# Context rows loaded during the norm, and two kinds of stores waited for a phase later

## The diff under test

The first two groups of context rows are put on the list of loads ahead of the norm before the cross-attention, in layers 2 and 3; their tiles live from there on. The wait for the stores of the butterflies' matrices moves from the end of the feed-forward phase into the norm behind it, whose extent now also keeps their tiles. The wait for the store of the gate rows moves from the end of the gate phase to the expert phase, ahead of its loads of gate rows (and, in `experts_sum`, of biases); the store has a semaphore of the whole program, and its source tile lives through the experts.

```diff
-def layer_norm(core, src, dst, scale_shift=None, add=None, jobs=(), mc=KC, parts=None):
+def layer_norm(core, src, dst, scale_shift=None, add=None, jobs=(), mc=KC, parts=None, stores=None):
...
         load_pending(core, block, loaded)
+        if stores is not None:
+            @block.sync
+            def _(sp):
+                sp.wait_ge(*stores)
...
+def begin_rows(core, sb, ctx_rows, groups):
+    begun = [(sb(f"rows_early{g}", P, 4, 2, D), sb(f"last_early{g}", 4, D)) for g in range(groups)]
+    for g, (rows, last) in enumerate(begun):
+        core.pending += [(rows[:, :, :, :], ctx_rows[4 * g:4 * g + 4, 0:2 * P, :].rearrange("b (p c) f -> p b c f", c=2)),
+                         (last[:, :], ctx_rows[4 * g:4 * g + 4, 2 * P, :])]
+    return begun
...
-        rows_sb, last_sb = sb("rows", P, 4, 2, D, n=DEEP), sb("last", 4, D, n=DEEP)
+        rows_sb = [r for r, _ in begun] + sb("rows", P, 4, 2, D, n=DEEP - len(begun))
+        last_sb = [r for _, r in begun] + sb("last", 4, D, n=DEEP - len(begun))
...
+                if g >= len(begun):
                     sp.dma_start(rows_sb[g % DEEP][:, :, :, :], ...)
...
-                if n == 0:
-                    pe.wait_ge(rows_in[g % DEEP], START + 32 * (g // DEEP + 1))
+                if n == 0 and g >= len(begun):
+                    pe.wait_ge(rows_in[g % DEEP], START + 32 * (g // DEEP + (g % DEEP >= len(begun))))
...
-            sp.dma_start(gate_rows[0:E, :], gate_t[:, :]).then_inc(kept, 16)
-            sp.wait_ge(kept, START + 16 * (1 + shared))
+            sp.dma_start(gate_rows[0:E, :], gate_t[:, :]).then_inc(core.gates_kept, 16)
+            if shared:
+                sp.wait_ge(kept, START + 16 * shared)
...
+            sp.wait_ge(core.gates_kept, 16 * core.gate_stores)
             for j in range(2):
                 fetch_rest(j, j)
...
+            sp.wait_ge(core.gates_kept, 16 * core.gate_stores)
             for j in range(2):
                 fetch_gate(0, j, j)
...
-        queue.wait_ge(self.kept, 32)
...
-        mlp(core, xn, f1, fb1, f2, fb2, xn, aside=Butterflies(core, core.dram, scratch, q, o, mem))
-    layer_norm(core, xn, core.x, (g3, b3), add=core.x)
+        aside = Butterflies(core, core.dram, scratch, q, o, mem)
+        mlp(core, xn, f1, fb1, f2, fb2, xn, aside=aside)
+        layer_norm(core, xn, core.x, (g3, b3), add=core.x, stores=(aside.kept, 32))
...
+    begun = begin_rows(core, sb, d["ctx"], 2)
     layer_norm(core, core.x, xn)
...
+    begun = begin_rows(core, sb, d["ctx"], 2)
     layer_norm(core, core.x, xn, jobs=((wq, q, bq),))
```

More of the change, by code:

```diff
@@ L64, in __init__ @@
         self.eps = self.keep("eps", [P, 2])
+        self.gates_kept, self.gate_stores = ctx.enter_context(nc.semaphore("gates_kept")), 0
     def keep(self, name, shape, dt=F32):
@@ L1421, in _, with cross_single @@
             loop(dve, batch)
-def cross_single(core, q, out, ctx_rows, row_w, row_src, row_bias, phi=None, phi_w=None, tops=None, product=None):
+def begin_rows(core, sb, ctx_rows, groups):
[4 more added lines that the diff above has]
+    return begun
+def cross_single(core, q, out, ctx_rows, row_w, row_src, row_bias, phi=None, phi_w=None, tops=None, product=None,
+                 begun=()):
     nc = core.nc
@@ L1467, in _ @@
                     sp.wait_ge(result_ready, START + g - DEEP + 1)
[L1468 to L1471, removed]
+                if g >= len(begun):
+                    sp.dma_start(rows_sb[g % DEEP][:, :, :, :], ctx_rows[4 * g:4 * g + 4, 0:2 * P, :]
+                                 .rearrange("b (p c) f -> p b c f", c=2)).then_inc(rows_in[g % DEEP], 16)
+                    sp.dma_start(last_sb[g % DEEP][:, :], ctx_rows[4 * g:4 * g + 4, 2 * P, :])\
+                      .then_inc(rows_in[g % DEEP], 16)
                 if phi is not None:
@@ L1686, in _, with gates @@
                 take(g)
-def gates(core, x, parts, w, bias, gate_rows, experts, first, shared=0, aside=(), split=True):
+def gates(core, x, parts, w, bias, gate_rows, gate_t, experts, first, shared=0, aside=(), split=True):
     nc = core.nc
@@ L1697, in gates @@
     whole, high_w, low_w, sources = first
+    core.gate_stores += 1
     with ExitStack() as mem:
@@ L1702, in gates @@
         top, total, inv, best, lead = (sb(n, [P, NG]) for n in ("top", "total", "inv", "best", "lead"))
-        gate_t = sb("gate_t", [E, N])
         ones = sb("ones", [1, N])
@@ L3282, in l0_ffn @@
     tiles = expert_tiles(core, sb, "relu", 512)
+    gate_t = sb("gate_t", 8, N)
     with ExitStack() as mem:
@@ L3285, in l0_ffn @@
         layer_norm(core, core.x, xn, parts=parts)
-        gates(core, xn, parts, gw, gb, scratch["gates"], 8, (tiles[0], tiles[1][0], tiles[2][0], (d["L0_ffn_w1"], d["L0_ffn_w2"])),
+        gates(core, xn, parts, gw, gb, scratch["gates"], gate_t, 8, (tiles[0], tiles[1][0], tiles[2][0], (d["L0_ffn_w1"], d["L0_ffn_w2"])),
               split=False)
@@ L3329, in l1_ffn @@
     tiles = expert_tiles(core, sb, "plain")
-    gates(core, xn, parts, wg, bg, scratch["gates"], 8, (tiles[0], tiles[1][0], tiles[2][0], (d["L1_ffn_We"],)),
+    gate_t = sb("gate_t", 8, N)
+    gates(core, xn, parts, wg, bg, scratch["gates"], gate_t, 8, (tiles[0], tiles[1][0], tiles[2][0], (d["L1_ffn_We"],)),
           aside=(lambda: nc.gpsimd.memset(k[:, :, :], 0.0),
@@ L3347, in l2_xattn @@
                         for k in range(KC)])
-    cross_single(core, q, hat, d["ctx"], w_sim, xn, b_sim[:, 0:1], tops=tops, product=xn)
+    cross_single(core, q, hat, d["ctx"], w_sim, xn, b_sim[:, 0:1], tops=tops, product=xn, begun=begun)
     context_mean(core, xn, tops, mixed)
@@ L3391, in l3_xattn @@
     linear(core, wk, q, qk)
-    cross_single(core, qk, o, d["ctx"], bk, q, zero[:, 0:1], phi=d["fside"], phi_w=phi_w[:, 0:1])
+    cross_single(core, qk, o, d["ctx"], bk, q, zero[:, 0:1], phi=d["fside"], phi_w=phi_w[:, 0:1], begun=begun)
     linear(core, wv, o, core.x, bias=bv, kind="residual")
@@ L3417, in l3_ffn @@
     tiles = expert_tiles(core, sb, "glu", P)
+    gate_t = sb("gate_t", 16, N)
     layer_norm(core, core.x, xn, parts=parts)
     elementwise(core, lambda: nc.vector.memset(no_bias[:, :], 0.0))
-    gates(core, xn, parts, wr, no_bias, scratch["gates"], 16,
+    gates(core, xn, parts, wr, no_bias, scratch["gates"], gate_t, 16,
           (tiles[0], tiles[1][0], tiles[2][0], (d["L3_ffn_Wgu"], d["L3_ffn_Wd"])), shared=2, split=False)
```

## The computation

```python
x = x + _L0_ffn_ref(_layernorm(x, axis=-1), ...)     # top 2 of 8 experts, gates from a softmax
x = x + _L1_ffn_ref(_layernorm(x, axis=-1), ...)     # attention, then experts
x = x + _L2_xattn_ref(_layernorm(x, axis=-1), ctx_1024, ...)   # one head, keys = values = context rows
x = x + _L2_ffn_ref(_layernorm(x, axis=-1), ...)     # two butterfly transforms with 1024 features
x = x + _L3_xattn_ref(_layernorm(x, axis=-1), ctx_1024, ctx_1024, fside, ...)   # one head, additive term
x = x + _L3_ffn_ref(_layernorm(x, axis=-1), ...)     # top 2 of 16 experts and two shared ones
```

## Baseline

| what | value |
|---|---|
| time, median of 3 runs | 3521.78 us (3519.72 to 3522.91) |
| profiled execution: its own time, its span | 3525.05 us, 3523.3 us |
| TensorE matmul busy | 3009.6 us (85%) |
| VectorE busy | 1964.7 us (56%) |
| ScalarE busy | 1283.2 us (36%) |
| GpSimd busy | 459.3 us (13%) |
| DMA moved | 181.74 MB, mean 52 GB/s |
| granted TensorE clock, mean | 0.908 |

### Its profile

The page is one execution under the profiler, slowest core; times in us unless marked ns, Lnnn a source line. Parts: engine busy times, 40 slices in busy tenths (PEclk is TensorE's granted clock), DMA queues, the critical chain, the costliest instruction groups (busy, mean ns, idle before and its releaser), DMA issues. The chain is left out here.

```text
span 3523.3 us, 100253 instructions
## 1 busy us (share of the span) xinstructions
PE 3009.6 (85%) x41123; PEld 2139.8 (61%) x41123; DVE 1964.7 (56%) x3615; ACT 1283.2 (36%) x2421; POOL 459.3 (13%) x732
## 2 busy tenths in 40 slices
PE   7779998986689997999987859698897978887999
PEld 3357774434367785777755427363574647775887
DVE  3556665845545553788846659453432543325665
ACT  2346663121144442555524420240351432213333
POOL 2223330010000000333313420000000000000000
PEclk8889999986789998999996979798998989987999
DMA  2021113300121101111100002240001510002333
GB/s 72 2 71 52 52 49 110 106 17 15 16 73 48 48 24 48 46 45 45 45 10 15 2 15 106 73 133 9 25 1 62 164 55 2 3 2 66 114 122 101
DMA packets 125874, 181.74 MB, mean 52 GB/s; under 512 B 19666, under 2 KB 94738, under 8 KB 121490
## 3 DMA queue, kind: packets, MB, share of 16 engines
q1 hardware_dynamic: 125620, 178.02, 16.8%
HBM read 171.21 MB, written 4.68 MB: 50 GB/s over the span
## 5 line engine op out<-in xcount | busy, mean ns | idle before, releaser
L117 PE MATMUL banks<-x_high,w_high 128*128 128x512 f32 x800 | 318.6, 398 | 32.2 <-DVEq L2032 12.9
L272 POOL TENSOR_TENSOR diag<-sb_ident,rstd 128x512 f32<-128x512 f32 x68 | 70.8, 1041 | 1991.0 <-DVE rstd L309 1971.4
L117 PE MATMUL banks<-x_low,w_high 128*128 128x512 f32 x800 | 315.5, 394 | 0.0
L117 PE MATMUL banks<-x_high,w_low 128*128 128x512 f32 x800 | 315.2, 394 | 0.0
L108 DVE TENSOR_TENSOR h_low<-h,h_high 128x512 fp32r<-128x512 f32 x232 | 159.7, 692 | 187.7 <-ACT h L1958 109.7
L232 ACT ACTIVATE sq<-cen 128x1024 f32<-128x1024 f32 x68 | 71.9, 1057 | 432.5 <-DVE cen L279 432.5
L117 PEld LDWEIGHTS banks<-x_high,w_high 128*128 128x128 f32 x800 | 152.9, 191 | 74.8 <-DVE w_low L108 9.1
L117 PE MATMUL banks<-ctx_high,w_high 128*128 128x258 f32 x512 | 158.9, 310 | 36.4 <-DVE pt L1404 18.2
L117 PEld LDWEIGHTS banks<-x_high,w_low 128*128 128x128 f32 x800 | 152.5, 191 | 33.1
L117 PEld LDWEIGHTS banks<-x_low,w_high 128*128 128x128 f32 x800 | 153.0, 191 | 30.2
L1256 PE MATMUL banks<-sb_ident,p 128*128 128x128 f32 x1024 | 140.4, 281 | 32.7 <-DVE k_t L1365 17.5
(11 more groups left out here) (446 smaller groups left out, 7156.4 us busy)
## 6 DMA issues: line engine op xcount, KB each, us to landing
ctx<-in_ctx_t SPq DMA_DIRECT2D x128, 257.0 KB, 2.7
rows<-in_ctx SPq DMA_DIRECT2D x32, 1024.0 KB
gate<-scratch_gates SPq DMA_DIRECT2D x36, 512.0 KB, 4.2
gate<-scratch_gates SPq DMA_DIRECT2D x16, 1024.0 KB
w<-in_L_ffn_Wgu SPq DMA_DIRECT2D x36, 256.0 KB, 2.8
w<-in_L_ffn_w SPq DMA_DIRECT2D x16, 512.0 KB, 5.3
q<-in_L_ffn_up_weights SPq DMA_DIRECT2D x7, 1024.0 KB, 4.8
q<-in_L_ffn_down_weights SPq DMA_DIRECT2D x7, 1024.0 KB, 4.7
```

The source lines that it names most:

```text
L117: ins = pe.matmul(to, w, x, start=(n == 0), stop=(n == last))
L272: nc.gpsimd.tensor_tensor(diag[:, t % 2, :, :], bcast(core.ident[:, :], 4), bcast(rstd[:, 4 * t:4 * t + 4], P, 2), ALU.mult).then_inc(diag ...
```

## Forecast, written ahead of the run

It took the kernel as phases ending in all-engine barriers, with DMA waits there paid in full and TensorE bounding the long stages; 4 + 4.5 + 5 + 5.5 - 1 = 18 us off gave 3504 us, range 3497 to 3512.

## Timing with the edit

The edit saved 0.74% of the run time.

The changed kernel takes 3491.94 us (median of 8 runs, 3486.39 to 3509.51) against 3520.75 us for the kernel before (8 runs, 3513.84 to 3524.32). The ratio is 0.9926 with a 95% interval of 0.9909 to 0.9943: 26.1 us less, 20 to 32 by the interval. That is faster, and by more than forecast.

What follows compares the result with a forecast made beforehand.

Steps and rivals of the forecast that it cites:

- the stores of the matrices: End of the feed-forward phase: SyncE's 4.1 us wait for the down matrix's store is covered by the next norm; 4 us off.
- the gate rows: Gate phases: of 6.4 us waiting for three stores, 4.5 us come back, since the experts' gate loads still wait for them.
- the context rows: Start of two cross-attentions: waits of 5.45 us and 7.53 us for rows, of which about 5 and 5.5 us go.
- a longer norm: Second norm with row loads: rows land after the projections' old start, making them about 1 us late.
- the landing of two row groups: Second norm: last weight load issued at 2659.07, rows land near 2670, against projections begun at 2669.25; about 1 us late.
- The way to be slower: Row loads crowd out weights, both norms end some 8 us late, shifted stages stay longer at low clock; about 3532 us; slower 0.03.

Runs made afterwards that it cites:

- the kernel with too many products in the gaps: Kernel before, all waits kept, plus unread matrix products: 11 calls behind the last butterfly product, 7 at each one-head cross-attention's start; 3523.48 us against 3519.1, ratio 1.0014.

## Afterwards

### Why the prediction was wrong

The forecast was 18 us less: 4 for the stores of the matrices, 4.5 for the gate rows, 5 and 5.5 for the context rows, less 1 for a longer norm, with a range of 10 to 25 us under the 3521.78 us measured earlier. The medians moved by 28.8 us and the ratio gives 26.1. The direction and the places named for a gain were right. The step that failed is the worth of a closed gap: the sum counts the wait alone and leaves TensorE's clock in the width of the range, as something that may come back sooner or later. In the runs two of the closed gaps gave back speed too, 3.0 us in the norm behind the store and about 3.4 us in the second cross-attention, and two terms of the sum came out too small, 4 us against 7.4 and 9.5 us against 15.1.

**The main cause.** Waits ended, and with two of them the slow matmuls behind them. The three parts of the change, each made alone, took off 7.4 us (stores of the matrices), 15.1 us (context rows) and 4.2 us (gate rows), 26.7 us in sum, against 26.1 for all of it: the parts add up. Most of it is the waits themselves, 3.9 + 5.4 + 6.3 + 2.3 = 17.9 us in the traces of the parts; the part that the forecast lacked is largely the clock. The intervals of the parts are wide (3.9 to 11.3, 10.6 to 19.7 and 0 to 8 us), so it is the lengths of the phases that tell wait from clock: the feed-forward phase, the norm behind it and the two cross-attentions agree within 0.3 us between the traces whose kernels leave them alone. And with all waits kept and TensorE busy with unread products, behind the last butterfly product and at the start of both cross-attentions, the kernel took 3513.07 us against 3519.01, ratio 0.9985 (0.9976 to 0.9994): about 5 us came back with no wait shortened.

**The stores of the matrices, sized at 4 us, gave 7.4.** SyncE's wait for the store, 4.1 us, was rightly read, and the feed-forward phase that ended with it lost 3.9 us with this part alone. But the norm behind it went from 27.54 to 24.54 us: its first eight matmuls took 6.67 us behind a gap of 5.38 us and take 3.67 us behind one of 1.32. The granted clock (the share of the full 2.4 GHz at which TensorE was let run) was 0.55 over the 6.67 us and 1.00 over the 3.67, and 0.75 and 0.85 over the whole norm. This is the plainest case, since nothing in that norm but a wait was added, and the same 24.54 us came when the gap was filled with products and the wait kept. The Trainium skill, in "TensorE: Matmul & The Clock Gate", section "HAM oscillation — how this bites in real kernels", describes, for a loop of matmuls, a TensorE that falls back to half rate in waits for a DMA and starts the next products at that rate; this trace agrees, with 6.67 and 3.67 us.

**The context rows, sized at 5 + 5.5 - 1 = 9.5 us, gave 15.1.** Three things were off. The waits were 5.4 and 6.3 us (from the start of the phase to the first transpose, 5.56 and 6.44 us before and 0.16 in both after), 1.2 us more than taken. The 1 us that the second norm was to lose was not lost: it took 31.46 us in every trace. The step that failed there is the landing of two row groups, put some 11 us behind the issue of the last weight load, after another pair of 1 MB loads, of which the second took 9.7 us. SyncE's last wait of 6.8 us, behind an issue that ended at 2634.75, puts the landing at 2641.55, 7.6 us after the second row load and 9.0 us after the last weight load were issued, and so about 1.1 us ahead of the projections. The rest, about 3.4 us, is the clock's, nearly all in the second use: behind the first transpose that phase took 114.97 us before, 112.16 with the whole change and 111.02 with the rows alone, at granted clocks of 0.92, 0.95 and 0.96, with TensorE busy for 109.49, 106.04 and 104.71 us. Loads that are further ahead do not explain it: behind the first transpose no idle time of TensorE over 0.15 us ends with a load in any of these traces, and with the wait kept and the gap filled with products the same phase lost 3.5 us. In the first use 5.05 us of idle time remain ahead of the phase, the first transposes still run at 0.50, and the part behind the first transpose took 110.90 us before, 110.96 with the rows alone and 109.29 with the whole change: no sure gain. With unread products in that gap it took 109.75 and 106.71 us in two traces (0.95 and 0.98, against 0.94 before), so 1 to 4 us may lie there still.

**The gate rows, sized at 4.5 of 6.4 us, are not contradicted.** Alone they gave 4.2 us, with an interval from 0 to 8. In the trace the three gate phases lost 5.4 us and the three expert phases took 3.2 us more, so 2.3 us were kept, half of the forecast. The reason given, that the gate's load still waits for the same store, is seen: TensorE began its first matmul of the experts of layer 1 ahead of the gate's load, and VectorE's first use of the gate, which still ended a wait for that load, came 1.4 us further into the phase.

**The way to be slower**, row loads that hold up both norms by some 8 us, did not come about: the norm of layer 3 kept its 31.46 us, and that of layer 2 took 19.33 us against 20.90.

What stays open: the kernel with too many products in the gaps was 5 us slower by its runs, while the phases of the table were 2.5 us shorter in its trace; the difference seems to lie in stages that were not touched, and no cause was shown.

### What to carry to other kernels

A wait at a barrier costs its own time and, where TensorE idles through it, can cost the slow matmuls behind it as well: read the first matmuls behind each gap and compare them with the same ones elsewhere; here 5.4 us of gap cost another 3.0. Closing one of two gaps that follow each other brought the wait but not the clock in the first use of the rows, where 5.05 us of idle time remained. And a wait moved behind the next barrier is gained only as far as its consumer lies later: for the matrices' store a whole norm, for the gate rows a couple of us in the expert phase, and 2.3 of the 5.4 us were kept.

### What the hardware showed unexpectedly

Transposes of 128 x 128 follow TensorE's clock like other matmuls: eight took 1.06 us behind a gap of 1.26 us, at a granted clock of 1.00, and sixteen 3.73 us behind one of 5.05 us, at 0.50. And stages that no edit touched move with the clock: the norm behind the experts of layer 0 took 34.58, 34.38 or 31.40 us in the traces, at a granted clock of 0.90, 0.90 and 1.00. The spans of one pair of profiles differed by 38.7 us where the ratio over all runs gives 26.1.
